# Transposes behind shuffles, a one-piece spectrum store, and a rearranged prologue in a fused spectral-filter and FFN kernel

### What is the reference?

```python
def conv(x, w1, b1, w2, b2):            # 8 blocks of 48 channels, complex weights
    xf = rfft2(x, axes=(1, 2), norm='ortho')
    o1 = complex(gelu(real(xf @ w1) + b1[0]), gelu(imag(xf @ w1) + b1[1]))
    o2 = softshrink(o1 @ w2 + b2, 0.01)  # on the real and the imaginary part
    return irfft2(o2, s=(H, W), axes=(1, 2), norm='ortho')

x = x + conv(layernorm_c(x), w1, b1, w2, b2)
t = x.reshape(B, H * W, C)
t = t + gelu(layernorm_t(t) @ in_weight.T + in_bias) @ out_weight
```

### What does the change do?

- The DMA transposes become items of their own (XT), at half slot (9, 1) and not (9, 0), behind the shuffles of that half slot; for the first batch of an image that comes next, its inverse W and all behind it move by one slot.
- The spectrum gets another layout in DRAM, so that a batch is stored by one DMA of 128 partitions and not by two of 64; a columns load becomes two DMAs, and the rows of the H-DFT matrix are permuted to match. The early part of the first columns load is gone.
- The FFN weights are loaded in eight pieces with a semaphore each, and the bias by ScalarE's queue at the start.
- The end of the prologue is an explicit list; in a part of the prologue the high part of the layer 1 split is made by ScalarE and not by GpSimd.
- In the scheduler, a paired item (W-DFT, inverse H, inverse W) is now barred next to a paired one, in place of the old rule on any TensorE item; layer 2 comes two half slots behind the split, the spectrum store two behind the W-DFT; two pace constants change.

```diff
+PIECES = 4
-        if n == PER_IMG - 1:
-            out += [(CLH, 0, 0), (SS, 0, 0)]
         out += [(YS, n, 0)]
+    out += [(SS, 0, 0)]
     out += [(CL, 0, 0), (CL, 1, 0)]
-    extra = {1: [(WL, 0, 0), (WOL, 0, 0)], 2: [(MG, i, 0) for i in range(4)], 3: [(MG, i, 0) for i in range(4, 8)],
-             4: [(SC, 0, 0)]}
-    for s in range(len(groups) + 3):
+    extra = {1: [(WL, i, 0) for i in range(PIECES)],
+             2: [(WOL, i, 0) for i in range(PIECES)] + [(MG, i, 0) for i in range(4)],
+             3: [(MG, i, 0) for i in range(4, 8)], 4: [(SC, 0, 0)]}
+    for s in range(len(groups)):
...
-        if 5 <= s < 11:
+        if s >= 5:
             spare += [(WO, i, 0) for i in range((s - 5) * 6, (s - 4) * 6)]
-        if s >= 8:
-            spare += [(WT, i, 0) for i in range((s - 8) * 3, (s - 7) * 3)]
-        if s == 8:
-            spare += [(X3, 0, 0)]
-        if s == 10:
-            spare = [(VLH, 0, 0)] + spare
...
+    g = len(groups) - 1
+    out += [(IH, g - 2, 0), (VS, g - 2, 0), (X3, 0, 0), (LO, g - 1, 2), (IH, g - 2, 1), (VS, g - 2, 1), (LO, g - 1, 3)]
+    out += [(L2, g - 1, 0), (L2, g - 1, 1), (L1, g, 0), (WO, 18, 0), (WO, 19, 0), (WO, 20, 0), (L1, g, 1), (LO, g, 0)]
+    out += [(WT, 0, 0), (L2, g - 1, 2), (LO, g, 1), (WT, 1, 0), (L2, g - 1, 3), (WO, 21, 0), (WO, 22, 0), (WO, 23, 0)]
+    out += [(L1, g, 2), (LO, g, 2), (WT, 2, 0), (L1, g, 3), (IH, g - 1, 0), (VS, g - 1, 0), (LO, g, 3), (L2, g, 0)]
+    out += [(WT, 3, 0), (IH, g - 1, 1), (VS, g - 1, 1), (L2, g, 1), (VLH, 0, 0), (WT, 4, 0), (L2, g, 2)]
+    out += [(WO, i, 0) for i in range(24, 3 * MT)] + [(L2, g, 3), (WT, 5, 0), (IH, g, 0), (VS, g, 0), (IH, g, 1), (VS, g, 1)]
+    out += [(WT, i, 0) for i in range(6, W_STEPS)]
...
-        out[4 if nxt % PER_IMG == 0 else 0, 0] = [(VL, nxt, 0)]
+        new = nxt % PER_IMG == 0
+        out[4 if new else 0, 0] = [(VL, nxt, 0)]
         out[3, 0] = [(X3, nxt, 0)]
-        out[5, 0] = [(IW, nxt, 0)]
-        out[6, 0] = [(IW, nxt, 1)]
-        out[7, 1] = [(AG, nxt, 0)]
-        out[8, 1] = [(NX, nxt, 0)]
-        out[9, 0] = [(XH, nxt, 0)]
+        out[5 + new, 0] = [(IW, nxt, 0)]
+        out[6 + new, 0] = [(IW, nxt, 1)]
+        out[7 + new, 1] = [(AG, nxt, 0)]
+        out[8 + new, 1] = [(NX, nxt, 0)]
+        out[9 + new, 0] = [(XH, nxt, 0)]
+        out[9 + new, 1] = [(XT, nxt, 0)]
...
-PACE_W = {1: (0, 3), 2: (156, 6), 3: (310, 9)}
-PACE_G = {1: (24, 12), 2: (200, 18), 3: (376, 20)}
+PACE_W = {1: (0, 3), 2: (168, 6), 3: (310, 9)}
+PACE_G = {1: (24, 14), 2: (200, 18), 3: (376, 20)}
...
     if kind == YS:
-        return [(WD, n, 1, 1)]
+        return [(WD, n, 1, 2)]
...
     if kind == L2:
-        return [(L2, n, q - 1, 1), (LO, n, q // 2 * 2 + 1, 1), (IH, n - 1, q % 2, 1), (L2, n - 1, 3, 1)] + [
+        return [(L2, n, q - 1, 1), (LO, n, q // 2 * 2 + 1, 2), (IH, n - 1, q % 2, 1), (L2, n - 1, 3, 1)] + [
...
-        was, busy = busy, any(i[0] in ON_PE for i in at[key])
-        pick = [i for i in todo if i[0] in ON_PE and not busy and ready(i) and not (i[0] in PAIRED and key[2] == 1 and was)]
+        was, paired = paired, any(i[0] in PAIRED for i in at[key])
+        pick = [i for i in todo if i[0] in ON_PE and not paired and ready(i) and not (i[0] in PAIRED and was)]
...
-            busy = True
+            paired = best[0] in PAIRED
+        at[key] += [i for i in fixed(key[0]).get(key[1:], []) if i[0] == XT]
...
-    Y = nc.dram_tensor("spectrum_w", [B, HALF, 2, H, 2 * C], F16, kind="Internal").ap()
+    Y = nc.dram_tensor("spectrum_w", [B, 2, HALF, 2, H // 2, 2 * C], F16, kind="Internal").ap()
...
+    start = [i.kind for i in PRO].index(SC)
+    LO_ON_POOL = [at for at, i in enumerate(PRO) if i.kind == LO and not start < at <= start + 40 and i.n < PER_IMG - 1]
...
             def store_spectrum(n):
                 p = n % 2
                 sp.wait_ge(y_evac, (n + 1) * TPB)
-                for th in range(2):
-                    sp.dma_start(rows_of(Y, n, th), y1[th * HT:(th + 1) * HT, p]).then_inc(y_stored[p], DMA)
+                sp.dma_start(spectrum_rows(n), y1[:, p]).then_inc(y_stored[p], DMA)
...
-                sp.dma_start(cols_of(g), Y_cols[:, k, :]).then_inc(cols_in[g % 2], DMA)
+                for th in range(2):
+                    sp.dma_start(cols_of(g)[th::2], spectrum_cols(g, th)).then_inc(cols_in[g % 2], DMA)
...
+            def load_w_in(i):
+                if i == 0:
+                    sp.wait_ge(wdft_done, PER_IMG * 2 * TPB)
+                m = slice(i * MT // PIECES, (i + 1) * MT // PIECES)
+                sp.dma_start(win_raw[:, m], w_in.rearrange("(m p) d -> p m d", p=P)[:, m]).then_inc(win_in[i], DMA)
...
-                if i.kind == XH:
+                if i.kind == XT:
                     transpose_x(i.n)
...
             def magnitude(part):
-                if part == 0:
-                    dve.wait_ge(win_in, 2 * DMA)
-                if part == 4:
-                    dve.wait_ge(wout_in, N_WOUT * DMA)
+                dve.wait_ge((win_in, wout_in)[part // 4][part % 4], DMA)
+                if part == 7:
+                    dve.wait_ge(bias_in, DMA)
...
+            with nc.allow_non_contiguous_dma(reason="one bias value per partition"):
+                act.dma_start(bin_sb[:, :], b_in.rearrange("(m p) -> p m", p=P)).then_inc(bias_in, DMA)
...
-            for i in PRO:
+            for at, i in enumerate(PRO):
                 work(i)
+                if i.kind == LO and at not in LO_ON_POOL:
+                    o1_high(i.n, i.part)
...
+    rows = np.arange(2 * H).reshape(2, PER_IMG, 2, TPB).transpose(0, 1, 3, 2).ravel()
+    forward = forward[rows]
```

More of the change, by code:

```diff
@@ L50 @@
 HEAD = 8
-EARLY_H = H - HEAD
+PIECES = 4
 EARLY_K = HALF - UG
@@ L55 @@
 NHD, NL1, NL2 = "Nyquist H-DFT", "Nyquist L1", "Nyquist L2"
-XL, ST, NM, YS, CL, CLH, SH, NSH, LO, NLO, VS = (
-    "x load", "x stats", "x normalise", "spectrum store", "columns load", "first columns load",
+XL, ST, NM, YS, CL, SH, NSH, LO, NLO, VS = (
+    "x load", "x stats", "x normalise", "spectrum store", "columns load",
     "shuffle", "Nyquist shuffle", "layer 1 split", "Nyquist layer 1 split", "inverse store")
-VL, VLH, X3, OUT, AG, NX, XH = (
-    "inverse load", "first inverse load", "x1 residual load", "out store", "x1 statistics", "x1 normalise", "x1 split")
+VL, VLH, X3, OUT, AG, NX, XH, XT = (
+    "inverse load", "first inverse load", "x1 residual load", "out store", "x1 statistics", "x1 normalise", "x1 split",
+    "x1 transpose")
 WL, WOL, MG, SC, WO, SW, SS = (
@@ L129, in prologue @@
             out += items[i:i + 1]
+    g = len(groups) - 1
[6 more added lines that the diff above has]
+    out += [(WT, i, 0) for i in range(6, W_STEPS)]
     out += [(XL, PER_IMG, 0), (XL, PER_IMG + 1, 0), (XL, PER_IMG + 2, 0), (VL, 0, 0), (ST, PER_IMG, 0), (NM, PER_IMG, 0)]
-    out += [(IW, 0, 0), (IW, 0, 1), (AG, 0, 0), (NX, 0, 0), (WD, PER_IMG, 0), (WD, PER_IMG, 1), (XH, 0, 0)]
+    out += [(IW, 0, 0), (IW, 0, 1), (AG, 0, 0), (NX, 0, 0), (WD, PER_IMG, 0), (WD, PER_IMG, 1), (XH, 0, 0),
+            (XT, 0, 0)]
     return out
@@ L201, in after @@
         return [(NL1, n, 0, 1)]
-    return [(NLO, n, 0, 1), (L2, img, 2 + q, 1)] + [(NL2, n, 0, 1)] * q
+    return [(NLO, n, 0, 2), (L2, img, 2 + q, 1)] + [(NL2, n, 0, 1)] * q
 def slots():
@@ L209, in slots @@
         for place, items in fixed(n).items():
-            at[(n,) + place] += items
+            at[(n,) + place] += [i for i in items if i[0] != XT]
     todo, opens = {}, {}
@@ L226, in slots @@
     put = {}
-    busy = False
+    paired = False
     for p, key in enumerate(keys):
@@ L291, in metaformer, with spectrum_rows, spectrum_cols, inverse_rows @@
     out_tiles = out.rearrange("b h w c -> (b h w) c").rearrange("(n t p) c -> n p t c", t=TPB, p=P)
-    Y_cols = Y.rearrange("b k r h c -> (r h) (b k) c")
     V_cols = V.rearrange("b k r h c -> (r h) (b k) c")
     PRO, LEFT, AT = with_banks()
-    def rows_of(D, n, th):
-        v = D[n // PER_IMG].rearrange("k r (q th part) c -> th q (k r) part c", part=TPB, th=2)
+    start = [i.kind for i in PRO].index(SC)
+    LO_ON_POOL = [at for at, i in enumerate(PRO) if i.kind == LO and not start < at <= start + 40 and i.n < PER_IMG - 1]
+    def spectrum_rows(n):
+        v = Y[n // PER_IMG].rearrange("th k r (q part) c -> q (th k r) part c", part=TPB)
+        return v[n % PER_IMG]
+    def spectrum_cols(g, th):
+        k = g % PER_IMG * UG
+        return Y[g // PER_IMG, th, k:k + UG].rearrange("k r i c -> (r i) k c")
+    def inverse_rows(n, th):
+        v = V[n // PER_IMG].rearrange("k r (q th part) c -> th q (k r) part c", part=TPB, th=2)
         return v[th, n % PER_IMG]
@@ L400, in cols_of @@
             return cols_sb[:, g % 2]
-        const_in, small_w_in, win_in, wout_in = (sem(n) for n in ("const_in", "small_w_in", "win_in", "wout_in"))
+        const_in, small_w_in, bias_in = sem("const_in"), sem("small_w_in"), sem("bias_in")
```

(37 more changed lines are left out.)

### What does the profiler show before the change?

How to read it: one execution, slowest core, us unless ns; L and a number is a source line. 1 busy time by engine, 2 the same in 40 slices (tenths; PEclk the granted TensorE clock), 3 DMA queues, 4 the chain that set the end, 5 groups by cost and what they waited for, 6 DMA issues and landing times.

```text
span 2219.7 us, 34477 instructions
## 1 busy us (share of the span) xinstructions
PE 2026.9 (91%) x13732; PEld 1124.0 (51%) x13732; DVE 1192.9 (54%) x2370; ACT 853.0 (38%) x1407; POOL 180.9 (8%) x303
## 2 busy tenths in 40 slices
PE   3586899899999999898999999899999999999999
PEld 1464345455554455554555455455555545555554
DVE  7476575455446755354556555444545445445553
ACT  6365454344344443343445334333333222222221
POOL 2145220000001210000001000000000000000000
PEclk7798899999999999999999999999999999999999
DMA  8754473243434642432334443323323222222220
GB/s 242 210 155 150 137 219 104 65 114 93 101 107 127 178 130 77 113 103 69 104 110 143 128 115 99 90 72 100 100 58 86 58 71 72 72 58 57 58 72 29
DMA packets 236344, 235.66 MB, mean 106 GB/s; under 512 B 118148, under 2 KB 227862, under 8 KB 236184
## 3 DMA queue, kind: packets, MB, share of 16 engines
q1 hardware_dynamic: 236112, 233.43, 37.8%
q10 hardware_dynamic: 72, 0.02, 0.0%
HBM read 106.79 MB, written 75.50 MB: 82 GB/s over the span
## 4 chain that ended last, share of the span: by engine, by line
PE 76%; DVE 6%; DMA 6%; SPq 5%; issue 3%; ACT 3%; POOL 2%; DVEq 0%; ACTq 0%; POOLq 0%
PE bank L1275 30%; PE bank L1287 30%; PE bank L1124 9%; PE bank L1114 4%; PE bank L1188 4%; DMA l1in<-gf 3%; SPq L523 2%; SPq L592 1%; DVE l2in L818 1%; DMA region_in<-inverse_h 1%; DMA spectrum_w<-y 1%; DVE stats L720 1%; ACT x3s L1055 1%; ACT stage_x L963 1%; DVE x3s L882 1%
## 5 line engine op out<-in xcount | busy, mean ns | idle before, releaser
L1287 PE MATMUL bank<-wout_hi,region_out 128*128 128x384 f16 x3072 | 824.5, 331 | 0.0
L1275 PE MATMUL bank<-region_in,win_hi 128*128 128x512 f16 x2304 | 691.2, 382 | 13.5 <-DMA region_in<-x3s 11.7
L1098 ACT ACTIVATE region_out<-bank,bin_sb,down 128x512 f32<-128x512 f32 x384 | 298.1, 776 | 802.8 <-PE bank L1275 802.8
L1287 PE MATMUL bank<-wout_lo,region_out 128*128 128x384 f16 x1536 | 506.7, 330 | 0.0
L1287 PEld LDWEIGHTS bank<-wout_hi,region_out 128*128 128x128 f16 x3072 | 303.4, 99 | 285.3 <-issue 95.9
L1275 PE MATMUL bank<-region_in,win_lo 128*128 128x512 f16 x1152 | 439.3, 381 | 0.0
L1275 PEld LDWEIGHTS bank<-region_in,win_hi 128*128 128x128 f16 x2304 | 219.7, 98 | 227.5 <-issue 18.5
L890 DVE TENSOR_SCALAR region_out<-region_out,up 128x512 f16<-128x512 f32 x384 | 183.8, 479 | 271.9 <-ACT region_out L1098 271.6
L892 DVE SCALAR_TENSOR_TENSOR region_out<-region_out,up 128x512 f16<-128x512 f32 x384 | 288.5, 751 | 13.7
L818 DVE SCALAR_TENSOR_TENSOR l2in<-o,sinv,l2in 96x512 f16<-96x512 f32 x128 | 101.9, 797 | 209.5 <-ACT l2in L996 198.7
L1287 PEld LDWEIGHTS bank<-wout_lo,region_out 128*128 128x128 f16 x1536 | 152.1, 99 | 91.2 <-issue 4.2
(11 more groups left out here) (92 smaller groups left out, 1533.2 us busy)
## 6 DMA issues: line engine op xcount, KB each, us to landing
x<-x_dram SPq DMA_DIRECT2D x34, 768.0 KB, 4.6
spectrum_w<-y SPq DMA_DIRECT2D x64, 384.0 KB, 4.9
l1in<-gf SPq DMA_DIRECT2D x256, 96.0 KB, 2.5
out_dram<-x SPq DMA_DIRECT2D x32, 768.0 KB, 3.5
cols<-spectrum_w SPq DMA_DIRECT2D x31, 768.0 KB, 5.8
inverse_h<-y SPq DMA_DIRECT2D x62, 384.0 KB
region_in<-inverse_h SPq DMA_DIRECT2D x62, 384.0 KB
stage_x<-x_dram SPq DMA_DIRECT2D x29, 768.0 KB, 5.5
```

The source lines that it names most:

```text
L1098: act.activation(h32[m % HBUF], bank[0][:, 0:NT], ACT.Gelu, bias=bin_sb[:, m:m + 1], scale=down[:, 0:1]).then_inc(gelu_done, 1)
L1275: mm = pe.matmul(bank[0][:, 0:NT].rearrange("p (t n) -> p t n", t=TPB), w[:, k, hid], xa[:, s, :, k], start=(i == 0), stop=(i == last))
L1287: mm = pe.matmul(bank[2 + t][:, 0:C], h16[m % HBUF][:, s, t * P:(t + 1) * P], w[:, m], start=(m == 0 and part == 0), stop=(m == MT - 1 and ...
```

### How long did it take before?

| | |
|---|---|
| time, median of 3 runs | 2223.16 us (2220.39 to 2226.17) |
| profiled execution, its own time | 2221.5 us |
| its span | 2219.7 us |
| TensorE (PE) busy | 2026.9 us (91%) |
| VectorE (DVE) busy | 1192.9 us (54%) |
| ScalarE (ACT) busy | 853.0 us (38%) |
| GpSimd (POOL) busy | 180.9 us (8%) |
| mean share of the 16 DMA engines, main queue | 37.8% |

### What was predicted before the run?

After the prologue TensorE was taken as the limit, busy 2026.9 of 2219.7 us, with only idle time to win. Prologue 15 us plus main loop 25 us made 40 us less: 2183 us predicted, between 2152 and 2214 us.

### What happened to the run time?

Run time went down by 4.6%.

The changed kernel takes 2120.61 us (median of 4 runs, 2117.52 to 2121.92) against 2223.32 us (median of 4 runs of the kernel before, beside it): a ratio of 0.9536, with a 95% interval of 0.952 to 0.9553.

A forecast was written before the change was run, and what follows sets the result against it.

The forecast's parts named there:

- The first row's term: Prologue: the early load of the first columns goes away, estimated at 3 us lost.
- The second row's term: Prologue: FFN weights in pieces and the bias on ScalarE's queue, ahead of a shuffle, win 8 of 13 us.
- The third row's: Prologue: the split's high part on ScalarE, not GpSimd, wins 7 of 7.85 us behind the scale reduction.
- The step that failed: Main loop: the new order wins 22 of 58.6 us of shuffle waits, the rest coming from other transfers.
- Layer 2's term: Main loop: layer 2 two half slots behind the split removes 12 of 15.7 us of waits.
- What was taken off: Main loop: 9 us off about 34, for two issues per columns load and transposes ending nearer the next batch.
- The strongest way to the other side: Main loop: transposes land after the next up-projection wants them, 31 batches at 1 us, shuffle waits stay: about 2240 us; slower 0.10.

### Why the forecast of 40 us fell short of 103 us

**Direction and prologue.** The forecast was faster, with 15 us from the prologue and 25 us from the main loop. The prologue gave 15.2 us (the FFN's first GELU at 217.1 us, not 232.3), but two of its four terms were wrong and cancel, which is luck (groups are counted from 0):

| stretch of the prologue | before | after | forecast | measured |
|---|---|---|---|---|
| start to the first H-DFT split | 66.0 | 62.4 | 3 us lost | 3.6 us won |
| to group 2's first layer 1 GELU (weight loads lie here) | 47.7 | 47.2 | 8 us won | 0.5 us won |
| to group 4's first layer 1 GELU (scale reduction) | 34.5 | 26.3 | 7 us won | 8.2 us won |
| to the FFN's first GELU | 84.1 | 81.2 | 3 us won | 2.9 us won |

The first row's term priced only the early columns load that goes away. With the old layout put back alone, and that early load still gone, the split starts at 65.0 us: its loss cost nothing that shows, and the new layout, with one store for each batch, gave 2.6 us (and brought the FFN forward by 5.3 us in all). The second row's term was sized from the issue times, 6.42 us for a shuffle's issue behind the weight loads. That issue is now 0.59 us and TensorE's waits for shuffles in the prologue fall from 13.6 to 3.5 us, but the shuffle takes 8.00 us to land among the weights' bytes, and VectorE's magnitudes and splits stand in the chain of that stretch as before. The third row's was right in its cause: with the split's high part back on GpSimd the stretch takes 34.5 us again.

**The main loop is what was missed: 86 us, not 25.** The step that failed is the one that gave the new order, transposes behind the shuffles, 22 of TensorE's 58.6 us of shuffle waits, "the rest coming from other transfers". It rested on two rows of the chain: a transpose issue of 2.84 us, and a shuffle that landed, as it was read, 5.33 us late behind an out store and a columns load. But 5.33 us is that shuffle's whole time to land, where the best take 2.1, and neither place is one of the long waits: TensorE waited 0.3 us at the first and 3.9 us at the second, which has no transpose ahead. Four other waits, 35.6 of the 58.6 us, were of one make: SyncE stood at the transposes until ScalarE had split x1, issued both (3.3 us), then a columns load, and only then a shuffle that had been ready up to 6.6 us before; it landed 13.9 us behind its split in the longest case. **This is the main cause of the outcome: with nothing but the transposes moved behind the shuffles, the kernel before goes from 2221 to 2161 us, 60 of the 103 us.** The same shuffle is then issued at once and lands 4.5 us behind its split, though the columns load is still ahead of it.

**The clock was not priced at all.** Behind each long wait the granted clock stayed at its lower level, 1.2 GHz, for a while (mean 0.60 to 0.76 over the 7 us behind the four). For the same 10,232 matmuls of the main loop TensorE was busy 1505.6 us before, 1485.0 with the transposes moved alone and 1480.4 in the changed kernel. So 25 us of the gain stand in no list of waits.

**Layer 2's term was right in its cause and nearly in size.** Of layer 2's 15.7 us of waits for the layer 1 split 12 were forecast to go, and all went. With layer 2 again one half slot behind the split, the changed kernel takes 2139.5 us, 19 us more: 12.9 us of layer 2's own waits, 5.3 us of shuffles and 4.5 us of busy time, less some small waits that went. But the lag isn't worth that by itself. With the new order, the lag and the rule on paired items put into the kernel before, on the old paces, it took 2172.8 us, 11.5 us above the order alone: layer 2's waits went, but shuffle waits rose by 15.2 us, those for inverse loads by 4.7 and busy time by some 7. One of the two longest shuffle waits again had transposes and a columns load ahead; lag and rule were not tried apart.

**What was taken off was about right in kind.** 9 us were taken off for two issues of each columns load and for late transposes. The transposes do end late three times, for 5.0 us; the two-piece columns load costs nothing that shows in the main loop (1508.3 us with it, 1507.3 without, read to some 7 us). The strongest way to the other side, transposes that end 1 us too late for each of 31 batches, did not come about: 28 of the 31 have no such wait.

Summed over the main loop: shuffles 45.6 us, layer 2 15.7, busy time 25.2, inverse loads 6.0 (they have no wait left), columns loads 3.5, less 9.5 for the new waits on transposes, the Nyquist shuffle and the last addition of a batch, makes 86.5 us, against 85.9 measured (1594.2 to 1508.3 us).

**What stays open.** Beside the order, the main loop has 24 us from the new schedule as a whole (1532.4 us with the order alone, 1508.3 in the changed kernel). Layer 2's lag is needed for it; the spectrum layout has no part in it that shows. How much is due to the rule on paired items, the paces, the later spectrum store, the same lag of the Nyquist layer 2 or the first batch of an image coming one slot later was not separated.

### What carries over to other kernels?

List the waits on a transfer one by one before sizing them: 4 of 16 held 60% of the time, and each showed a ready transfer standing behind one whose data was not ready, on a queue that issues in order. Price a long TensorE wait at more than its length where the rows behind it show a lower granted clock. After changing a scheduler's rule, look again at what stands ahead of each critical transfer: here a lag and a rule that removed 15.7 us of one wait, on the old paces, brought 15.2 us of another.

### What did the hardware show that was not expected?

A shuffle that is issued right behind a large transfer pays for it: in the kernel before shuffles land in 2.1 us at best and 2.5 at the median, but in 5.3 us behind a columns load of 768 KB, and in the changed kernel one takes 8.00 us among the weight pieces. The Trainium skill ("DMA: Bandwidth & Descriptors", section "Queues, rings and completion order") says that SyncE's DMAs share one ring on each of the 16 DMA engines and that descriptors are taken in ring order; the landing times agree.

Putting the high part of the layer 1 split back on GpSimd in the whole prologue lengthened the prologue by 10.9 us, but the median time of the kernel by only 6.9: in the profiled execution, the shortest of its four, the main loop took 7.1 us less with the same items in the same order, half of it idle time and half busy time of TensorE. No run here shows why.
